# Leaving out the idle matmuls into the score banks at the start of attention

## The diff under test

The helper `busy` and its three uses are taken out: 16 idle matmuls in the lead, 16 in the first turn and 8 in the second, where the single-head units have none. In the lead the early `continue` becomes an `else`, so that the six single-head units now also have an idle matmul of 320 columns into `pST` behind them.

```diff
-            WARM = 2
@@
-                    def busy(c):
-
-                        keep_clock(nc, 1, pS[c % 2][:, :, 0:160], identb, pint[:, :, 0:160])
-
                     def S(n, c):
                         S_room(n, c)
-                        if n < WARM:
-                            busy(c)
                         S_half(n, c, 0)
                         S_half(n, c, 1).then_inc(s_S, 1)
@@
                         S_room(n, c)
                         pe.wait_ge(s_only[n % 2], 32 * (n // 2 + 1))
-                        if n < WARM:
-                            busy(c)
                         for qt in range(2):
@@
                     def S_and_ST(ahead, c, n, g, h2):
 
                         S_room(ahead, c)
-                        if n < WARM:
-                            busy(c)
                         S_half(ahead, c, 0)
@@
                     for c in range(LEAD):
                         if c >= 6 and HEADS[c] in Q_only:
                             S_full(0, c)
-                            continue
-                        S(0, c)
+                        else:
+                            S(0, c)
                         keep_clock(nc, 2 if c < 6 else 1, pST[c % 2][:, 0, :, 0:160], identb, pint[:, :, 0:160])
                         if c == 12:
                             Z(0, 0)
```

## The computation

```python
h = tok(x, scharr)                                  # (32, 256, 256)
qkv = fake_quant(h, axis=-1) @ fake_quant(qkv_w, axis=0).T + qkv_b
q, k, v = split_heads(qkv)                          # 16 heads, D = 16
attn = einsum('bhnd,bhmd->bhnm', fake_quant(q), fake_quant(k)) * D ** -0.5
attn = softmax(attn, axis=-1)
out = einsum('bhnm,bhmd->bhnd', attn, fake_quant(v))
h = layernorm(h + fake_quant(out) @ fake_quant(proj_w, axis=0).T + proj_b)
h = layernorm(h + moe(h))
```

## Where the time went without the edit

| what | value |
|---|---|
| time, median of 3 runs | 883.55 us (881.64 to 884.59) |
| the profiled execution: its own time, its span | 882.54 us, 880.8 us |
| spans of the eight cores | 874.7 to 880.8 us |
| TensorE busy, share of the span | 830.1 us, 94% |
| VectorE busy, share of the span | 683.7 us, 78% |
| one score reduction (512 of them) | 685 ns |
| idle matmuls into the score banks | 40, first at 270.8 us, last at 308.1 us |
| lead, first unit to first turn | 270.8 to 283.1 us |
| third turn, 309.5 to 322.5 us | TensorE busy 11.93, VectorE 12.45 us |

### One profiled run, no edit

The page is one execution under the profiler, slowest core; times in us unless marked ns, Lnnn a source line. Parts: engine busy times, 40 slices in busy tenths (PEclk is TensorE's granted clock), DMA queues, the critical chain, the costliest instruction groups (busy, mean ns, idle before and its releaser), DMA issues. The chain is left out here.

```text
span 880.8 us, 19621 instructions; the slowest of 8 cores (874.7 to 880.8 us)
## 1 busy us (share of the span) xinstructions
PE 830.1 (94%) x7440; PEld 532.2 (60%) x7440; DVE 683.7 (78%) x1476; ACT 523.0 (59%) x685; POOL 429.6 (49%) x592
## 2 busy tenths in 40 slices
PE   5899999999998999999999999999999799999996
PEld 5899999788873333333333333333333368888885
DVE  3787667498998899999999999999998444455334
ACT  3444444698941777778887887777778232242221
POOL 4248322255656454477777765654551133323323
PEclk9999999999999999999999999999999999999998
DMA  7665553188772323432332122212200101211221
GB/s 197 201 207 179 180 180 109 41 302 310 287 269 94 113 85 124 139 111 101 135 112 72 57 85 85 85 47 82 86 13 1 49 6 65 62 38 51 92 65 36
DMA packets 30892, 100.32 MB, mean 114 GB/s; under 512 B 4144, under 2 KB 6320, under 8 KB 30672
## 3 DMA queue, kind: packets, MB, share of 16 engines
q1 hardware_dynamic: 30800, 99.08, 34.3%
HBM read 67.54 MB, written 27.33 MB: 108 GB/s over the span
## 5 line engine op out<-in xcount | busy, mean ns | idle before, releaser
L1144 DVE TENSOR_REDUCE neg_max<-pS 128x2 f32<-128x512 f32 x512 | 334.3, 685 | 17.7 <-PE pS L953 6.2
L1087 ACT ACTIVATE probs<-pST,exp_scale 128x1024 f32<-128x1024 f32 x256 | 279.6, 1118 | 101.8 <-PE pST L980 101.5
L1014 PE MATMUL pO<-probs,V 128*32 128x256 f32 x2048 | 163.2, 391 | 1.1 <-ACT ot L1094 1.1
L932 PE MATMUL pS<-K,Q 32*128 32x256 bf16 x516 | 100.7, 273 | 8.0 <-DVE neg_max L1144 2.0
L953 PE MATMUL pS<-K 128*128 128x256 bf16 x508 | 98.8, 276 | 9.9 <-DVE neg_max L1144 6.5
L1389 POOL TENSOR_TENSOR prod_lo<-raw,prod_hi 128x512 fp32r<-128x512 f32 x36 | 46.7, 1298 | 110.8 <-ACT prod_hi L1458 110.8
L980 PE MATMUL pST<-qT,K 32*128 32x256 bf16 x1024 | 100.1, 272 | 0.0
L932 PEld LDWEIGHTS pS<-K,Q 32*128 32x128 bf16 x516 | 30.1, 92 | 106.0 <-DVE neg_max L1144 64.9
L277 POOL TENSOR_TENSOR gray_lo<-gray,gray_hi 128x516 fp32r<-128x516 f32 x32 | 41.7, 1302 | 82.4 <-ACT gray_hi L316 82.4
L1474 ACT ACTIVATE K<-pG 128x512 f32<-128x512 f32 x36 | 21.5, 597 | 98.5 <-PE pG L1563 98.5
L859 POOL TENSOR_SCALAR neg_max_parts<-neg_max 128x16 bf16<-128x16 f32 x64 | 16.6, 260 | 128.5 <-DVE neg_max L1144 128.5
(11 more groups left out here) (294 smaller groups left out, 1860.4 us busy)
## 6 DMA issues: line engine op xcount, KB each, us to landing
xin<-x SPq DMA_DIRECT2D x32, 768.0 KB, 5.1
raw<-qkv_scratch SPq DMA_DIRECT2D x32, 768.0 KB, 4.5
qkv_scratch<-qk SPq DMA_DIRECT2D x16, 1024.0 KB, 4.8
qkv_scratch<-vt SPq DMA_DIRECT2D x16, 512.0 KB, 5.6
weight_of_expert<-expert_weights_scratch SPq DMA_DIRECT2D x30, 256.0 KB, 3.2
K<-Q SPq DMA_DIRECT2D x64, 64.0 KB, 2.0
gate_raw<-gate_t SPq DMA_DIRECT2D x4, 576.0 KB, 5.4
up_raw<-up_t SPq DMA_DIRECT2D x4, 576.0 KB, 5.4
```

The lines of the kernel that those rows point to most:

```text
L932: return nc.tensor.matmul(pS[c % 2][:, qt, :], Q[r][rows, g, qt * P:qt * P + P], K[r][rows, g, :], start=True, stop=True)
L1014: last = nc.tensor.matmul(pO[32 * j:32 * j + 32, g % 2, :], V[r][:, kt, 8 * (g // 2) + 2 * j + g % 2, :], pr_[g % 2][:, j, kt, :], start=( ...
L1087: nc.scalar.activation(pr_[g % 2][:, 2 * h2:2 * h2 + 2, :, :], pST[h2][:, :, :, :], ACT.Exp, scale=esc[:, 0:1]).then_inc(s_exp, 1)
L1144: nc.vector.tensor_reduce(nm[n % 2][:, :, h], pS[c % 2][:, :, :], AXX, ALU.max, negate=True).then_inc(s_red, 1)
```

## On the chip

The kernel now needs 0.51% less time.

| | before | after |
|---|---|---|
| median time | 884.31 us (7 runs) | 878.81 us (7 runs) |
| ratio, 95% interval | | 0.9949 [0.9934, 0.9964] |
| profiled execution: its own time, span | 882.54 us, 880.8 us | 881.39 us, 879.7 us |
| TensorE busy | 830.1 us | 826.1 us |
| VectorE waiting for scores, page section 5, ahead of the reductions | 17.7 us | 14.4 us |

The account below looks back on a forecast made before the run. Idle matmuls in the reduction loop were taken to bound the lead, and TensorE's work the first two turns; savings of 1.5, 1.2 and 0.5 us sum to 3.2, giving 880.4 us, range 878.4 to 883.6.

Parts of the forecast that it names:

- The main cause: Where score units begin: the idle matmul waits for its bank ahead of the scores, lengthening the reduction loop by 0.13-0.25 us.
- All three terms: Savings forecast for the start of attention: lead 1.5 us, first turn 1.2 us, second turn 0.5 us, sum 3.2 us.
- The lead: Score units ahead of the turns: 15 gaps at about 0.67 instead of 0.77 us, giving 1.5 us.
- That floor: VectorE's score reductions: back to back they were taken to run 0.645 us apart.
- the 0.25 us that the forecast put on one ahead of a 32-row unit: TensorE's score units: an idle matmul delays the next real matmul by 0.25 us before a 32-row unit.
- The first turn: First attention turn: without 3.0 us of idle matmuls TensorE needs 9.9 us; 11.7 us taken instead of 12.90, saving 1.2 us.
- VectorE's bound: First turn: VectorE, busy 11.18 us, limits it to about 11.0 us; some waits left make it 11.7.
- The second turn: Second attention turn: 13.50 us, all TensorE; VectorE's 12.50 and the third turn's 13.0 us bound it, saving 0.5 us.
- the turns behind it run as before: Turns after the second: unchanged, so all of the 3.2 us should reach the end.
- The clock: Rival, one in ten: TensorE idles more in the lead, its granted clock falls to the lower level, net 888 us.
- the six idle matmuls that the change adds behind the single-head units: In the lead, into the other banks: they stand where TensorE waits 0.19 us for VectorE anyway.
- The price that the forecast put on a fall: Clock fall: ten units at 1.0 instead of 0.65 us and half a turn at 10 instead of 6 lose 7.5 us.

## Review

### Why the prediction was right, and which of its terms were too small

**The main cause.** An idle matmul into a score bank had to wait until VectorE had reduced that bank, and the real scores had to wait behind it. So it lengthened the loop from one reduction to the next, and where TensorE had no idle time at all it lengthened that engine's sum. Without the 40 of them VectorE, with its reductions, sets the pace of the later lead and of the first turn, and in the second it is the busier engine. That is worth 4.3 us, measured from the start of the attention stage to the end (615.4 to 611.1 us in the mean of the eight cores). Left out in the lead alone they gave 1.8 us, left out in the turns alone 2.5 us; the two add up. The prediction named this cause and a sum of three stages, and forecast 3.2 us and 880.4 us; the kernel took 878.81 us, near the lower end of the range of 878.4 to 883.6. All three terms were too small, and a fourth was left out.

**The lead: 1.5 us forecast, 1.8 measured.** The step taken was that reductions can't follow each other faster than 0.645 us and would do so at 0.67 in the whole lead. That floor was mis-sized: it was read from three reductions of a later turn, one of whose two steps was held up by its scores (0.61 and 0.68 us), and two reductions whose scores are there start 0.60 us apart. With the idle matmuls gone the later ten units ran 0.595 us apart, at that floor. The first six had another limit than the step had it: there TensorE issues without a pause in both kernels, and its own sum for a unit sets the pace. Its timeline there, first of the kernel before (core 1), then of the changed kernel (core 6):

```profile
271.84 0.39 PE L932 MATMUL pS<-K,Q 32*128 32x256 bf16 x2
272.16 0.45 PE L69 MATMUL pST<-proj_int_T,identb 128*128 128x320 bf16 x2
272.44 0.30 PE L69 MATMUL pS<-proj_int_T,identb 128*128 128x320 bf16 x1
272.67 0.39 PE L932 MATMUL pS<-K,Q 32*128 32x256 bf16 x2
```

```profile
274.90 0.39 PE L931 MATMUL pS<-K,Q 32*128 32x256 bf16 x2
275.22 0.45 PE L69 MATMUL pST<-proj_int_T,identb 128*128 128x320 bf16 x2
275.60 0.39 PE L931 MATMUL pS<-K,Q 32*128 32x256 bf16 x2
```

A unit takes 272.67 - 271.84 = 0.83 us before and 275.60 - 274.90 = 0.70 after. So an idle matmul costs 0.13 us there, not the 0.25 us that the forecast put on one ahead of a 32-row unit. The first 14 reductions went from 10.66 to 9.02 us, and 0.15 us came from the idle matmul ahead of the very first unit.

**The first turn: 1.2 us forecast, 1.7 measured.** The forecast put VectorE's bound at 11.0 us and allowed 0.7 us of waits on top. The turn went from 12.61 to 10.93 us, so the bound held and the 0.7 us were a term too many. Read from VectorE's busy time, the bound had small waits in it already: the turn's first eight reductions take 5.12 us, (5.12 - 0.69) / 7 = 0.63 us apart, where 0.60 is the pace without any wait.

**The second turn: 0.5 us forecast, 0.66 measured**, 13.67 to 13.01 us. Against the step that the turns behind it run as before, the third turn, which has no idle matmul in either kernel, lost 0.19 us more (13.20 to 13.01 us). That goes with the idle matmuls of the turns: with those alone left out it takes 13.01 us, with those of the lead alone left out 13.20. What holds it up is not shown. After it the turns are alike.

**The clock: one in ten forecast.** It stayed at 1.00 in the lead and the first turns on all eight cores of the profiled execution. But the forecast treated the six idle matmuls that the change adds behind the single-head units as something that costs nothing and does nothing. They cost nothing, and they hold the clock: with these six alone taken out again, seven of eight cores fell to the lower level in the lead or the first turn and the five of them without other losses took 1.3 to 1.8 us longer, while the one core that kept its clock took the same 611.1 us as the change. So the clock held for a reason that the forecast didn't have, and in this it was lucky. The gain over all runs was then 0.15% instead of 0.51%. The Trainium skill says of this in "TensorE: Matmul & The Clock Gate", section "What's actually happening", that the slow level is the default and that activity releases it; those traces fit that as far as they go, as the clock fell where TensorE had less to do, with a unit's two score matmuls at 0.39 us before the fall and 0.60 us after it. The price that the forecast put on a fall, 7.5 us, was four to six times too high for the kernel without the six: on the core that lost 1.8 us the lead took 0.3 us more, the first turn 1.5 us, and in the second turn, 13.02 us, nothing was lost any more.

**Place or amount.** With the 16 idle matmuls of the lead all kept but moved behind the scores, the lead took 9.89 us, between 10.58 and 8.94. So of the lead's 1.64 us about 0.7 came from the place and 0.9 from the amount: the amount counted among the first six units, where TensorE never waits, and not among the later ones. The same trial in the turns was not made. That the amount counts there is argued from TensorE's busy time in the two turns before, 12.83 of 12.90 and 13.50 of 13.50 us, and not shown apart from the place.

### What to carry to other kernels

Idle matmuls that hold TensorE's clock belong behind the work that another engine waits for, not between the release of a buffer and its refill. Behind it they fill a wait that is there anyway, if there is one; where TensorE never waits they cost time in either place. Before one calls them free or useless, take out only those and look at the granted clock on every core, since a fall can come on seven cores and miss the eighth. And a floor for a loop should be read from instructions that wait for nothing: two reductions back to back tell it (0.60 us here), a merged group with small hidden waits doesn't (0.645).

### What the runs showed that was not expected

In three of the experiments a core or two lost 1.7 us ahead of the lead, in code that is the same in all kernels: 7.6 us from the maxima to the first score reduction instead of 5.9 to 6.1. A window of core 7 with the idle matmuls left out of the lead alone, TensorE's timeline there, and the same two places on core 0 of the changed kernel:

```profile
266.00:271.00 5.00, 4.35 (x14) 1.66 (x15) 3.94 (x18) 0.81 (x1) 0.74 (x1) 0.72 0.00 0
...
266.47 0.27 PE L1033 MATMUL pM<-ident,qkv_ext 128*6 128x128 f32 x1 [1.56 <-DVE qkv_ext L1117]
...
267.51 5.75 PE L69 MATMUL pST<-proj_int_T,identb 128*128 128x512 bf16 x18
```

```profile
267.54 0.27 PE L1024 MATMUL pM<-ident,qkv_ext 128*6 128x128 f32 x1 [1.63 <-DVE qkv_ext L1108]
...
268.58 4.06 PE L69 MATMUL pST<-proj_int_T,identb 128*128 128x512 bf16 x17
```

On core 7 the granted clock of the window is 0.72, and the 18 idle matmuls queued ahead of the first score unit take 5.75 us; with the clock at 1.00 that group takes 4.06 us in the changed kernel (one of the 18 has no record there). It is the idle matmuls that are late here, and the first scores wait behind them. The wait ahead of them doesn't explain the fall by itself: it was 1.56 us on this core, and 1.63 us on the core that kept its clock. Five of the 32 cores of the four experiments show it, and none of the sixteen of the kernels before and after; what picks the core stays open.
